# A vision tower's head pipeline: one root operation a step, norms on ScalarE, and attention in blocks of 64 tokens

## The chip, the cores and the metric

The kernel runs as one program on one core of a Trainium2 chip. The metric is the device time of one execution in microseconds (us). Before the change it is 280.09 us, the median of three runs from 279.47 to 284.34. Tiles have 128 partitions; the core's engines work side by side, each through its own queue in order, and wait for each other by semaphores.

## The reference

2,048 tokens (128 images of 16 patches) of width 128 pass through patch embedding, attention within an image under a decay, and a mixture of 64 experts of which each token takes two.

```python
y = conv(concat([x, shifted x ...]), conv_w) + conv_b      # 16x16 patches, 4x4 per image
h = layernorm(y, 1e-3) * gamma + beta; h = h @ dense_w + dense_b
x = layernorm(h); q, k, v = x @ wq.T + bq, x @ wk.T + bk, x @ wv.T + bv   # 8 heads of 16
out[b, i] = sum_j (q_i . k_j / 4) * gamma_h ** (i - j) * v_j              # j <= i < 16
h = h + silu(x @ wg.T + bg) * out
x = layernorm(h); scores = sigmoid(x @ gate_w.T); top 2, normalized, times 2.5
pos = rank of the pair within its expert; buf[expert, pos] = x, dropped from 256 on
routed = silu(buf @ w1) * (buf @ w3) @ w2, gathered and weighted
h = h + shared expert(x) + routed
```

## The kernel before

Tokens stand in 16 tiles of 128 (NT). The head pipeline is a loop over steps i from 0 to 20, written out by hand for each engine; in step i each engine works on several tiles at once, at different depths. PE (TensorE) embeds tile i+1 (`embed`: y transposed, and y times the dense weights), transposes the normalized tile i (`turn_xn`), projects tile i-1 to q, k, values and gates (`project`), forms the scores of tile i-2 (`scores`), the value products of tile i-3 (`attend`), transposes the second norm of tile i-4 (`turn_xf`), forms its router's logits (`logits`) and counts expert places of tile i-5 (`places`). Between these stand the convolution products of the next group of four tiles, two a step up to step 10 (`conv_step`, 128x512 each).

The heads are told apart by masks: `qm` is q four times over, each copy with one head in four left in, and `kT` stands in two copies with one half of the partitions each. So one product of `kT[:, n]` with `qm` gives four heads' scores of 128 by 128 tokens; two fill the banks S0 and S1. Only tokens of one image meet, so most of each square is multiplied away by `decay` on DVE (VectorE, `decay_scores`, L848). `attend` then makes eight products with 128 weight columns and 16 columns of values.

Each tile is normalized three times: after the convolution (1), before attention (2) and before the experts (3). DVE takes mean and variance, POOL (GpSimd) adds epsilon and raises to -0.5 (`rstd`, L966 and L967, 128x1 each), and DVE applies it (L774, `norm_h` L830, `norm_h2` L838). DVE also adds the biases of values and gates (L824) and chooses the two experts (`head_steps` L745 to L768). POOL's queue further holds, for each step, the running count (`accumulate`, L974 and L975) and two indirect transfers that send the tile's rows to their slots in the expert buffer in memory (`send`, L985), which are the ones of tile i-6. ACT (ScalarE) copies from PSUM to SBUF (`evac_qk` and others), adds the q and k biases, and takes silu and tanh.

Behind the pipeline, SP loads rows of the expert buffer, PE, ACT and DVE run 17 groups of four experts' blocks, POOL and SP store them; then the shared expert for 8 pairs of tiles, while POOL gathers the results by 32 indirect transfers (L1024); DVE weights and adds them (L937).

```python
for i in range(LAST):                      # POOL's order before
    if i < NT:            rstd(i, ystat, LN_TOK, mv1, ve1, rs1, r1_ready)
    if 0 <= i - 6 < NT:   send(i - 6, 0)
    if 0 <= i - 5 < NT:   accumulate(i - 5)
    if i < NT:            rstd(i, hstat, LN, mv2, ve2, rs2, r2_ready)
    if 0 <= i - 6 < NT:   send(i - 6, 1)
    if 0 <= i - 3 < NT:   rstd(i - 3, h2stat, LN, mv3, ve3, rs3, r3_ready)
```

Of the kernel before, what the change touches and what calls it, by code (L numbers as in the profile page):

```python
# [40 lines left out]
TS = 2  # L41
# [9 lines left out]
QM = 4  # L51
NE = 64
# [9 lines left out]
BIG = 1 << 20  # L62
LN_TOK, LN = 1e-3, 1e-5
ROUTE_SCALE = 2.5
ROWS = NE * CAP + NOV * BLK
# [3 lines left out]
def constants():  # L69
# [6 lines left out]
    decay = np.zeros((P, HEADS, P), np.float32)  # L76
    for h in range(HEADS):
        decay[:, h] = np.where(keep, gam[h] ** np.maximum(j - i, 0).astype(np.float32), 0.0)
# [9 lines left out]
NC_CONST = 3 * P + 2 * NE + QM + HEADS * P  # L88


def tower(nc, xp, xe, wp, we, sq, w13, w2, vecs, rows, cst, out):
    ctx = ExitStack()
    with ctx:
# [3 lines left out]
        def sem(name):  # L97
# [35 lines left out]
        mhalf = sb("mhalf", [P, 1])  # L133
# [9 lines left out]
        x2T = sb("x2T", [P, NT, P])  # L143
        st1, st2, st3 = (sb(f"st{n}", [P, 2, 6]) for n in (1, 2, 3))
        mv1, mv2, mv3 = (sb(f"mv{n}", [P, 2, 2]) for n in (1, 2, 3))
        ve1, ve2, ve3 = (sb(f"ve{n}", [P, 2, 1]) for n in (1, 2, 3))
        rs1, rs2, rs3 = (sb(f"rs{n}", [P, 2, 1]) for n in (1, 2, 3))
        xn = sb("xn", [P, 2, P])
        xnT = sb("xnT", [P, 2, P])
        qm = sb("qm", [P, 2, QM, P])  # L150
        kT = sb("kT", [P, 2, 2, P])
        vg = sb("vg", [P, 4, 2 * P])
        ST = sb("ST", [P, 2, HEADS, P])
# [4 lines left out]
        sg = sb("sg", [P, NE])  # L158
        top = sb("top", [P, 8])
        topi = sb("topi", [P, 8], U32)  # L160
        idx = sb("idx", [P, 4, TOPK])
        OH = sb("OH", [P, 4, TOPK, NE], BF16)
        acc = sb("acc", [P, 3, NE], BF16)
        ssum = sb("ssum", [P, 1])
        srec = sb("srec", [P, 1])
        mpos = sb("mpos", [P, TOPK, NE])
        pos = sb("pos", [P, TOPK])
        over = sb("over", [P, TOPK])
        place = sb("place", [P, TOPK])
# [29 lines left out]
        bank = [ctx.enter_context(nc.psum_tensor(f"bank{n}", [P, 512], F32)) for n in range(8)]  # L199
# [11 lines left out]
        filled_tile, filled, pr_zeroed = sem("filled_tile"), sem("filled"), sem("pr_zeroed")  # L211
        spare_filled = sem("spare_filled")
        ones_set, kT_zeroed = sem("ones_set"), sem("kT_zeroed")
# [3 lines left out]
        y_ps, ystat, r1_ready, h_ready, hstat, r2_ready = (sem(n) for n in (  # L217
            "y_ps", "ystat", "r1_ready", "h_ready", "hstat", "r2_ready"))
        xn_ready, xnT_ps, xnT_ready = sem("xn_ready"), sem("xnT_ps"), sem("xnT_ready")
        qk_ps, vg_ps, qk_ready, vg_ready, g_ready = (sem(n) for n in (  # L220
            "qk_ps", "vg_ps", "qk_ready", "vg_ready", "g_ready"))
        s_ps, st_ready, av_ps, av_read, h2stat, r3_ready, h2_ready = (sem(n) for n in (
            "s_ps", "st_ready", "av_ps", "av_read", "h2stat", "r3_ready", "h2_ready"))
        xf_ready, x2T_ps, x2T_ready, lg_ps, th_ready, oh_ready = (sem(n) for n in (
            "xf_ready", "x2T_ps", "x2T_ready", "lg_ps", "th_ready", "oh_ready"))
# [42 lines left out]
        LAST = NT + 5  # L268
        FILLS = NE * CAP // P // FILLR
# [9 lines left out]
        def _(sp):  # L279
# [15 lines left out]
            sp.dma_start(C[:, 0:NC_CONST - HEADS * P], cst[:, 0:NC_CONST - HEADS * P]).then_inc(c_in, 16)  # L295
            sp.dma_start(R[:, :], rows.partition_broadcast(P)).then_inc(r_in, 16)
            load_group(1)
            sp.dma_start(decay, cst[:, NC_CONST - HEADS * P:]).then_inc(decay_in, 16)
            sp.wait_ge(filled_tile, 1)
            main = buf[0:NE * CAP].rearrange("(p r) w -> p r w", p=P)  # L300
            spare = buf[NE * CAP:].rearrange("(p r) w -> p r w", p=P)
# [74 lines left out]
        def _(pe):  # L376
# [27 lines left out]
            def turn_xn(t):  # L404
                pe.wait_ge(xn_ready, t + 1)
                if t >= 4:
                    pe.wait_ge(x2T_ready, t - 3)
                nc.tensor.transpose(TR[:, 0:P], xn[:, t % 2], ident).then_inc(xnT_ps, 1)

            def project(t):  # L410
                pe.wait_ge(xnT_ready, t + 1)
# [6 lines left out]
                nc.tensor.matmul(VG[:, 0:2 * P], xnT[:, t % 2], wvg, start=True, stop=True).then_inc(vg_ps, 1)  # L418

            def scores(t):  # L420


                pe.wait_ge(qk_ready, t + 1)
                if t >= 1:
                    pe.wait_ge(st_ready, 2 * t)
                for n, s in enumerate((S0, S1)):
                    mm = nc.tensor.matmul(s[:, :], kT[:, t % 2, n], qm[:, t % 2].rearrange("p a i -> p (a i)"),  # L427
                                          start=True, stop=True)
                mm.then_inc(s_ps, 1)

            def attend(t, n):

                if n == 0:
                    pe.wait_ge(vg_ready, t + 1)
                    if t >= 2:
                        pe.wait_ge(th_ready, t - 1)
                pe.wait_ge(st_ready, 2 * t + n + 1)
                for hh in range(n * QM, (n + 1) * QM):
                    mm = nc.tensor.matmul(O[:, hh * HD:(hh + 1) * HD], ST[:, t % 2, hh],  # L439
                                          vg[:, t % 4, hh * HD:(hh + 1) * HD], start=True, stop=True)  # L440
                if n == 1:
                    mm.then_inc(av_ps, 1)

            def places(t):

                pe.wait_ge(oh_ready, t + 1)
                if t == 0:
                    pe.wait_ge(before_ready, 1)
                    pe.wait_ge(ones_set, 1)
                if t >= 1:  # L450
                    pe.wait_ge(acc_ready, t)
                pe.wait_ge(av_read, min(t + 3, NT))
                pe.wait_ge(th_ready, t + 1)
                for k in range(TOPK):
                    mm = nc.tensor.matmul(O[:, 0:NE], before[:, :], OH[:, t % 4, k],
                                          start=(k == 0), stop=(t == 0 and k == TOPK - 1))
                if t >= 1:
                    mm = nc.tensor.matmul(O[:, 0:NE], ones[:, :], acc[:, t % 3], start=False, stop=True)
                mm.then_inc(pos_ps, 1)

            def turn_xf(t):
                pe.wait_ge(xf_ready, t + 1)
                pe.wait_ge(xnT_ready, min(t + 4, NT))
                nc.tensor.transpose(TR[:, 0:P], xrow[:, t % XR], ident).then_inc(x2T_ps, 1)

            def logits(t):
                pe.wait_ge(x2T_ready, t + 1)

                if t >= 1:
                    pe.wait_ge(pos_read, t)  # L470
                pe.wait_ge(av_read, min(t + 2, NT))
                nc.tensor.matmul(O[:, 0:NE], x2T[:, t], gw, start=True, stop=True).then_inc(lg_ps, 1)

            def shared_up(p):

                pe.wait_ge(x2T_ready, TS * (p + 1))
# [34 lines left out]
            for i in range(LAST):  # L511
                if 0 <= i - 2 < NT:
                    scores(i - 2)
                if 0 <= i - 4 < NT:
                    turn_xf(i - 4)
                if 0 <= i - 3 < NT:
                    attend(i - 3, 0)
                if 0 <= i - 1 < NT:
                    project(i - 1)
                if 0 <= i - 3 < NT:  # L520
                    attend(i - 3, 1)
                conv_step(i, 0)
                if i < NT:
# [557 lines left out]
```

## Time and profile before

| | |
|---|---|
| median of 3 runs | 280.09 us |
| profiled execution | 275.83 us, its span 274.0 us |
| PE busy | 193.2 us (70%) |
| DVE busy | 154.3 us (56%) |
| POOL busy | 127.1 us (46%) |
| ACT busy | 79.5 us (29%) |
| head pipeline, first statistics to last send | 19.3 to 166.5 us |
| experts, from the first transposes | 170.8 to 217 us |
| gathers and final sums | 220.9 to 271.6 us |

The span is the time from the first to the last instruction of the program. Busy shares are means over stages with different limits; the stages are to be read by themselves.

### The profile page before, as it was taken

What the parts mean: (1) busy time and instruction counts of PE and PEld (TensorE: products, weight loads), DVE (VectorE), ACT (ScalarE), POOL (GpSimd) and SP (SyncE); (2) the same over time, 40 slices, a digit from 0 to 9 for tenths busy, and PEclk for the clock granted to TensorE, in tenths of its full rate; (3) what the DMA queues carried; (4) which work ended last, traced back from release to release, by engine and by line L of the source; (5) the groups of instructions that cost most, each with busy time, mean ns of one, the idle gap of its engine ahead of it and who ended that gap; (6) DMA issues with size and microseconds to landing.
All of it is one profiled execution on the core that took longest, in us unless ns stands there. A gap on an engine that the chain in (4) does not pass through costs nothing.

```text
span 274.0 us, 3866 instructions
## 1 busy us (share of the span) xinstructions
PE 193.2 (70%) x1048; PEld 137.4 (50%) x1048; DVE 154.3 (56%) x568; ACT 79.5 (29%) x209; POOL 127.1 (46%) x214
## 2 busy tenths in 40 slices
PE   0897999989998879986885520999999855423100
PEld 0233566755655656763565410889989633212000
DVE  2424566776877787777688478245545522110076
ACT  0032844444234543343441000444444211000000
POOL 3003323365655666555655467032231067777720
PEclk9999999999999997797997555799999999955555
DMA  6999999999996000000000004867723512221223
GB/s 251 352 381 349 422 403 417 368 387 299 269 185 127 22 19 11 22 10 19 22 23 23 15 29 122 244 198 254 229 81 96 158 46 51 54 54 48 51 81 102
DMA packets 29068, 43.12 MB, mean 157 GB/s; under 512 B 2736, under 2 KB 21232, under 8 KB 27760
## 3 DMA queue, kind: packets, MB, share of 16 engines
q1 hardware_dynamic: 26032, 35.47, 40.4%
q0 software_dynamic: 3008, 7.34, 9.2%
q8 instruction: 10, 0.16, 0.2%
q14 instruction: 18, 0.15, 0.2%
HBM read 24.71 MB, written 18.09 MB: 156 GB/s over the span
## 4 chain that ended last, share of the span: by engine, by line
PE 36%; DVE 19%; issue 19%; POOL 15%; DMA 6%; another core or an unknown queue 2%; ACT 1%; SPq 1%; DVEq 0%; POOLq 0%; ACTq 0%
PE bank L559 6%; PE bank L550 6%; POOL rs L967 6%; POOL expert_rows L985 5%; PE bank L391 4%; PE bank L542 4%; DMA X<-xp 4%; PE bank L427 4%; PE bank L439 4%; DVE h L937 3%; POOL ve L966 2%; DVE vg L824 2%; DVE xrow L838 2%; DVE mpos L798 2%
## 5 line engine op out<-in xcount | busy, mean ns | idle before, releaser
L1024 POOL DMA_INDIRECT X<-expert_rows,slots x32 | 32.0, 1001 | 22.8 <-DMA expert_rows<-ys 13.4
L985 POOL DMA_INDIRECT expert_rows<-xrow,slots x32 | 34.0, 1063 | 11.4 <-issue 7.4
L966 POOL TENSOR_SCALAR ve<-mv 128x1 f32<-128x1 f32 x48 | 9.1, 189 | 64.3 <-DVE mv L748 33.1
L439 PEld LDWEIGHTS bank<-vg,ST 128*128 128x128 f32 x256 | 34.0, 201 | 4.8 <-issue 4.1
L427 PE MATMUL bank<-qm,kT 128*128 128x512 f32 x64 | 34.9, 673 | 0.0
L391 PE MATMUL bank<-X,W 128*128 128x512 f32 x48 | 26.8, 656 | 7.9 <-DVE W L713 6.7
L439 PE MATMUL bank<-vg,ST 128*128 128x16 f32 x256 | 32.3, 260 | 0.0
L627 ACT ACTIVATE qm<-bank,bqm,C 128x128 f32<-128x128 f32 x64 | 24.1, 456 | 19.7 <-PE bank L415 19.7
L967 POOL TENSOR_TENSOR rs<-ve,mhalf 128x1 f32<-128x1 f32 x48 | 26.8, 557 | 4.0
L903 DVE TENSOR_TENSOR hT<-bank,gs 64x512 f32<-64x512 f32 x17 | 11.8, 694 | 22.6 <-ACT gs L682 22.6
L1012 POOL DMA_DIRECT2D expert_rows<-ys x12 | 9.1, 760 | 28.5 <-DVE ys L916 28.5
L848 DVE TENSOR_TENSOR ST<-bank,C 128x512 f32<-128x512 f32 x32 | 20.4, 678 | 0.4 <-PE bank L427 0.4
L559 PE MATMUL bank<-EW,hT 64*128 64x128 f32 x128 | 18.4, 284 | 0.5 <-DVE hT L903 0.4
L674 ACT ACTIVATE xbT<-bank 128x512 f32<-128x512 f32 x17 | 10.1, 597 | 28.2 <-PE bank L542 28.2
L550 PE MATMUL bank<-xbT,EW 128*128 128x128 f32 x128 | 18.0, 286 | 0.0
L427 PEld LDWEIGHTS bank<-qm,kT 128*128 128x128 f32 x64 | 12.5, 213 | 10.7 <-issue 10.4
L542 PE MATMUL bank<-C,xb 128*128 128x128 f32 x68 | 11.9, 304 | 8.3 <-DMA xb<-expert_rows 8.3
L559 PEld LDWEIGHTS bank<-EW,hT 64*128 64x128 f32 x128 | 15.4, 187 | 2.5 <-issue 0.9
L550 PEld LDWEIGHTS bank<-xbT,EW 128*128 128x128 f32 x128 | 16.4, 200 | 0.4 <-issue 0.3
L488 PE MATMUL bank<-SQ,shT 128*128 128x128 f32 x32 | 6.7, 341 | 12.3 <-DVE shT L856 10.4
L391 PEld LDWEIGHTS bank<-X,W 128*128 128x128 f32 x48 | 8.3, 206 | 13.8 <-DMA X<-xp 11.2
L856 DVE TENSOR_TENSOR shT<-bank,shg 128x256 f32<-128x256 f32 x8 | 3.4, 425 | 18.4 <-ACT shg L652 9.3
(114 smaller groups left out, 348.9 us busy)
## 6 DMA issues: line engine op xcount, KB each, us to landing
expert_rows<-EW SPq DMA_DIRECT2D x10, 1024.0 KB, 22.1
X<-xp SPq DMA_DIRECT2D x12, 512.0 KB, 14.9
xb<-expert_rows SPq DMA_DIRECT2D x16, 256.0 KB, 3.8
expert_rows<-ys POOLq DMA_DIRECT2D x12, 256.0 KB, 3.4
EW<-w SPq DMA_DIRECT2D x4, 512.0 KB, 12.6
EW<-wp SPq DMA_DIRECT2D x3, 640.0 KB, 6.9
XE<-xe SPq DMA_DIRECT2D x4, 384.0 KB, 16.8
expert_rows<-ys SPq DMA_DIRECT2D x4, 256.0 KB, 2.3
```

Source lines behind the costliest of these rows:

```text
L391: mm = nc.tensor.matmul(CONV[:, :], w, x, start=(j == 0), stop=(j == NCH + 1))
L427: mm = nc.tensor.matmul(s[:, :], kT[:, t % 2, n], qm[:, t % 2].rearrange("p a i -> p (a i)"), start=True, stop=True)
L439: mm = nc.tensor.matmul(O[:, hh * HD:(hh + 1) * HD], ST[:, t % 2, hh], vg[:, t % 4, hh * HD:(hh + 1) * HD], start=True, stop=True)
L542: mm = nc.tensor.transpose(XT[u][:, e * BLK:(e + 1) * BLK], xb[:, v, e], ident)
L550: mm = nc.tensor.matmul(GU[u][:, e * BLK:(e + 1) * BLK], w[:, e], xbT[:, u, e], start=True, stop=True)
L559: mm = nc.tensor.matmul(Y[u][:, e * P:(e + 1) * P], hT[HID:P, u, e], w[HID:P, e], start=True, stop=True)
L627: nc.scalar.activation(qm[:, t % 2, m], QK[:, 0:P], ACT.Identity, bias=bqm[:, m:m + 1], scale=head[:, m:m + 1])
L848: nc.vector.tensor_tensor(ST[:, t % 2, n * QM:(n + 1) * QM].rearrange("p a i -> p (a i)"), s[:, :], decay[:, n * 512:(n + 1) * 512], ALU.m ...
L966: own(pool.tensor_scalar(ve[:, t % 2], mv[:, t % 2, 1:2], 1.0, eps, ALU.mult, ALU.add))
L967: pool.tensor_tensor(rs[:, t % 2], ve[:, t % 2], mhalf[:, :], ALU.pow).then_inc(ready, 1)
L985: pool.indirect_dma_start(buf, bass.IndirectOffsetOnAxis(ap=slots[:, k, t:t + 1], axis=0), xrow[:, t % XR], None, bounds_check=NE * CAP - ...
L1024: pool.indirect_dma_start(pr[:, t, k], None, buf, bass.IndirectOffsetOnAxis(ap=slots[:, k, t:t + 1], axis=0), bounds_check=NE * CAP - 1, o ...
```

## The change

- **Roots.** In step i POOL takes one set of variances: norm 1 of tile i, norm 2 of tile i-1 and norm 3 of tile i-4, side by side in `MV`. One addition and one power on 128x3 serve all three; two small products give the negated mean times the root (`NM`). `rstd` stands first in POOL's step.
- **Norms on ACT.** `norm_h` and `norm_h2` become activations with pointer scale `RS` and bias `NM`. Both are transposed into one PSUM tile (`turn`) and copied out by one activation (`evac_turned`). Norm 2 comes a step later than before, and so does norm 3.
- **Biases of values and gates** become a product of PE: a matrix of ones with the bias split into three bf16 rows, made by POOL before its first root. ACT copies values and takes silu straight from PSUM.
- **Blocks of 64 tokens.** Four score products have 64 rows (half of the heads), 64 weight columns and 4 x 64 moving columns; sixteen value products have 64 rows, 64 weight columns and 16 moving ones. Scores and value products share two banks. The decay table and the product with it (one operation now) halve, and `kT` is one copy.
- **Choice and slots.** The choice works on tanh directly; sigmoid and the weights `pw` are computed for all tiles after the pipeline. The count starts at the expert's first slot, so that a place is a slot. Pairs that overflow go to a spare row, and the indirect transfers have no bounds check; POOL's clearing of `pr` goes. `send` of both choices comes in step i for tile i-5, behind `accumulate`.

PE's order inside a step changes with it. The diff, cut to its core:

```diff
+            def rstd(i):
+                if i < NT:
+                    pool.wait_ge(ystat, i + 1)
+                if 0 <= i - 1 < NT:
+                    pool.wait_ge(hstat, i)
+                if 0 <= i - 4 < NT:
+                    pool.wait_ge(h2stat, i - 3)
...
+                own(pool.tensor_tensor(VE[:, :], MV[:, b, :, 1], EPS[:, :], ALU.add))
+                own(pool.tensor_tensor(RS[:, b], VE[:, :], mhalf[:, :], ALU.pow))
+                pool.sem_inc(rs_ready, 1)
+                for k in (1, 2):
+                    ins = pool.tensor_scalar(NM[:, b, k:k + 1], MV[:, b, k, 0:1], RS[:, b, k:k + 1], -1.0,
+                                             ALU.mult, ALU.mult)
+                ins.then_inc(nm_ready, 1)
...
+            own(pool.tensor_copy(bpart[:, 0], vg_bias))
+            own(pool.tensor_tensor(brest[:, 0], vg_bias, bpart[:, 0], ALU.subtract))
+            own(pool.tensor_copy(bpart[:, 1], brest[:, 0]))
+            own(pool.tensor_tensor(brest[:, 1], brest[:, 0], bpart[:, 1], ALU.subtract))
+            own(pool.tensor_copy(bpart[:, 2], brest[:, 1]))
+            for n in range(3):
+                own(pool.tensor_copy(bvg[n * BP:n * BP + 1], bpart[n * BP:n * BP + 1, n]))
...
-                for n, s in enumerate((S0, S1)):
-                    mm = nc.tensor.matmul(s[:, :], kT[:, t % 2, n], qm[:, t % 2].rearrange("p a i -> p (a i)"),
+                for c in range(NTB):
+                    for n in range(2):
+                        rows, toks = slice(n * P // 2, (n + 1) * P // 2), slice(c * TB, (c + 1) * TB)
+                        mm = nc.tensor.matmul(S[toks, n, 0:QM * TB], kT[rows, t % 2, toks], qm[rows, t % 2, :, toks],
...
+                for hh in range(HEADS):
+                    for c in range(NTB):
+                        toks = slice(c * TB, (c + 1) * TB)
+                        mm = nc.tensor.matmul(S[toks, c, AVC + hh * HD:AVC + (hh + 1) * HD], ST[toks, t % 2, hh],
+                                              vg[toks, t % 4, hh * HD:(hh + 1) * HD], start=True, stop=True)
...
+                nc.tensor.matmul(VG[:, 0:2 * P], ones[0:3 * BP, :], bvg[0:3 * BP, :], start=False, stop=True
+                                 ).then_inc(vg_ps, 1)
...
+                nc.scalar.activation(xn[:, t % 2], h[:, t], ACT.Identity, bias=NM[:, b, 1:2], scale=RS[:, b, 1:2]
+                                     ).then_inc(xn_ready, 1)
```

POOL's queue in one step of the middle, before: `ve` and `rs` are the two operations of one root, `acc` the count, and a line with DMA is a send.

```order
L985 DMA expert_rows<-xrow,slots 20480x128
L974 TENSOR_TENSOR acc<-acc,OH 128x64
L975 TENSOR_TENSOR acc<-acc,OH 128x64
L966 TENSOR_SCALAR ve<-mv 128x1
L967 TENSOR_TENSOR rs<-ve,mhalf 128x1
L985 DMA expert_rows<-xrow,slots 20480x128
L966 TENSOR_SCALAR ve<-mv 128x1
L967 TENSOR_TENSOR rs<-ve,mhalf 128x1
L966 TENSOR_SCALAR ve<-mv 128x1
L967 TENSOR_TENSOR rs<-ve,mhalf 128x1
```

The same place of POOL's queue in the changed kernel:

```order
L1004 TENSOR_TENSOR VE<-MV,EPS 128x3
L1005 TENSOR_TENSOR RS<-VE,mhalf 128x3
L1008 TENSOR_SCALAR NM<-MV,RS 128x1 x2
L1017 TENSOR_TENSOR acc<-acc,OH 128x64
L1018 TENSOR_TENSOR acc<-acc,OH 128x64
L1029 DMA expert_rows<-xrow,slots 20608x128 x2
```

Three roots that stood between the sends are one at the head of the step, and both sends stand at its end.

PE's queue in step 10, before. S0 and S1 are banks of PSUM and read as bank; L427 is scores, L439 value products, L391 convolution, L408 and L464 the transposes, L401 and L402 the embedding.

```order
L427 MATMUL bank<-qm,kT 128x512 x2
L464 MATMUL bank<-C,xrow 128x128
L439 MATMUL bank<-vg,ST 128x16 x4
L414 MATMUL bank<-xnT,SQ 128x128
L415 MATMUL bank<-xnT,SQ 128x128
L418 MATMUL bank<-SQ,xnT 128x256
L439 MATMUL bank<-vg,ST 128x16 x4
L391 MATMUL bank<-XE,WE 128x512
L408 MATMUL bank<-C,xn 128x128
L455 MATMUL bank<-OH,before 128x64 x2
L458 MATMUL bank<-acc,ones 128x64
```

PE's queue in step 10 of the changed kernel, up to the bias product (L450), behind which stand one convolution product and the embedding:

```order
L474 MATMUL scores<-vg,ST 64x16 x16
L409 MATMUL bank<-XE,WE 128x512
L488 MATMUL bank<-OH,before 128x64 x2
L489 MATMUL bank<-acc,ones 128x64
L431 MATMUL bank<-C,xrow 128x128
L434 MATMUL bank<-C,xn 128x128
L463 MATMUL scores<-qm,kT 64x256 x4
L493 MATMUL bank<-SQ,xT 128x64
L441 MATMUL bank<-xT,SQ 128x128
L442 MATMUL bank<-xT,SQ 128x128
L449 MATMUL bank<-SQ,xT 128x256
L450 MATMUL bank<-bvg,ones 128x256
```

The value products, one convolution product and the places moved ahead of the transposes; scores, logits and projections moved behind them.

## Rows read from the trace of the kernel before

**Rows 1.** Windows: length; busy us of the engines (instructions); granted clock; DMA share; GB/s

```profile
86.20:94.30 8.10, 7.41 (x42) 4.89 (x41) 6.13 (x28) 3.19 (x10) 5.02 (x10) 1.00 0.09 27
102.40:110.50 8.10, 7.53 (x36) 5.06 (x36) 6.17 (x28) 3.09 (x10) 5.02 (x10) 0.75 0.05 17
```

**Rows 2.** Chain that ended last: start us, us, what; one early step

```profile
33.79 1.72 PE bank L427 x4
35.51 0.80 PE bank L439 x8
36.84 0.43 PE bank L418 x2
37.28 0.80 PE bank L439 x8
38.08 0.95 PE bank L391 x2
39.47 0.86 PE bank L391 x2
40.33 1.72 PE bank L427 x4
```

**Rows 3.** Timeline, step 10: start us, us, engine, line, operation [idle before <-releaser]

```profile
88.16 0.29 DVE L742 BATCH_NORM_STATS2 st<-bank 128x6 f32<-128x128 f32 x1
...
89.83 1.06 POOL L985 DMA_INDIRECT expert_rows<-xrow,slots  x1 [0.24 <-issue]
...
90.55 1.50 ACT L627 ACTIVATE qm<-bank,bqm,C 128x128 f32<-128x128 f32 x4 [1.06 <-PE bank L415]
...
91.71 0.19 POOL L966 TENSOR_SCALAR ve<-mv 128x1 f32<-128x1 f32 x1
...
91.98 0.57 POOL L967 TENSOR_TENSOR rs<-ve,mhalf 128x1 f32<-128x1 f32 x1
92.58 0.35 DVE L830 TENSOR_SCALAR xn<-h,mv,rs 128x128 f32<-128x128 f32 x1 [0.69 <-POOL rs L967]
92.77 1.09 POOL L985 DMA_INDIRECT expert_rows<-xrow,slots  x1 [0.22 <-issue]
...
92.98 0.33 PE L408 MATMUL bank<-C,xn 128*128 128x128 f32 x1 [0.28 <-DVE xn L830]
...
96.27 0.29 DVE L742 BATCH_NORM_STATS2 st<-bank 128x6 f32<-128x128 f32 x1
...
97.92 1.06 POOL L985 DMA_INDIRECT expert_rows<-xrow,slots  x1 [0.24 <-issue]
```

**Rows 4.** Timeline: last statistics of y, last send, first expert transposes

```profile
128.73 0.29 DVE L742 BATCH_NORM_STATS2 st<-bank 128x6 f32<-128x128 f32 x1
...
165.49 0.97 POOL L985 DMA_INDIRECT expert_rows<-xrow,slots  x1 [0.30 <-issue]
...
170.75 1.97 PE L542 MATMUL bank<-C,xb 128*128 128x128 f32 x8 [8.34 <-DMA xb<-expert_rows]
```

**Rows 5.** Groups by line: count | busy us, mean ns of one | idle before, releasers

```profile
L1024 POOL DMA_INDIRECT X<-expert_rows,slots x32 | 32.0, 1001 | 22.8 <-DMA expert_rows<-ys 13.4 <-issue 9.4
L966 POOL TENSOR_SCALAR ve<-mv 128x1 f32<-128x1 f32 x48 | 9.1, 189 | 64.3 <-DVE mv L748 33.1 <-DVE mv L815 24.9 <-DVE mv L781 5.4
L974 POOL TENSOR_TENSOR acc<-acc,OH 128x64 bf16<-128x64 bf16 x16 | 5.0, 311 | 2.5 <-DVE OH L764 2.2
```

**Rows 6.** Timeline, start of the pipeline

```profile
18.30 0.29 DVE L727 TENSOR_TENSOR cvec<-bank,R 128x128 f32<-128x128 f32 x1 [0.47 <-PE bank L498]
...
19.25 0.30 DVE L742 BATCH_NORM_STATS2 st<-bank 128x6 f32<-128x128 f32 x1 [0.66 <-PE bank L402]
...
19.87 0.18 POOL L966 TENSOR_SCALAR ve<-mv 128x1 f32<-128x1 f32 x1 [16.58 <-DVE mv L748]
```

**Rows 7.** The page's first line

```profile
span 274.0 us, 3866 instructions
```

**Rows 8.** Timeline, DVE's last sum of the shared layer

```profile
260.01 0.42 DVE L862 TENSOR_TENSOR h<-bank,h 128x256 f32<-128x256 f32 x1 [6.97 <-issue]
```

More of the change, by code:

```diff
@@ L51 @@
 QM = 4
+BP = 32
+TB = 64
+NTB = P // TB
+AVC = QM * TB
 NE = 64
@@ L75, in constants @@
     keep = (j // T == i // T) & (j >= i)
-    decay = np.zeros((P, HEADS, P), np.float32)
+    full = np.zeros((P, HEADS, P), np.float32)
     for h in range(HEADS):
-        decay[:, h] = np.where(keep, gam[h] ** np.maximum(j - i, 0).astype(np.float32), 0.0)
+        full[:, h] = np.where(keep, gam[h] ** np.maximum(j - i, 0).astype(np.float32), 0.0)
+    decay = np.concatenate([full[c:c + TB, :, c:c + TB] for c in range(0, P, TB)])
     decay *= np.float32(HD ** -0.5)
@@ L197, in tower @@
             "p (t k d) -> p t k d", t=NT, k=TOPK)
-        bank = [ctx.enter_context(nc.psum_tensor(f"bank{n}", [P, 512], F32)) for n in range(8)]
+        bank = [ctx.enter_context(nc.psum_tensor(f"bank{n}", [P, 512], F32)) for n in range(5)]
+        S = ctx.enter_context(nc.psum_tensor("scores", [P, 2, 512], F32))
+        bank += [S[:, 0], S[:, 1], ctx.enter_context(nc.psum_tensor("bank7", [P, 512], F32))]
         CONV, A, TR, QK, VG, S0, S1, O = bank
@@ L449, in places, with logits @@
                     pe.wait_ge(ones_set, 1)
[L450 to L467, printed above, removed]
+                pe.wait_ge(acc_ready, t + 1)
                 if t >= 1:
                     pe.wait_ge(pos_read, t)
-                pe.wait_ge(av_read, min(t + 2, NT))
-                nc.tensor.matmul(O[:, 0:NE], x2T[:, t], gw, start=True, stop=True).then_inc(lg_ps, 1)
+                for k in range(TOPK):
+                    nc.tensor.matmul(O[:, 0:NE], before[:, :], OH[:, t % 4, k], start=(k == 0), stop=False)
+                nc.tensor.matmul(O[:, 0:NE], ones[:, :], acc[:, t % 3], start=False, stop=True).then_inc(pos_ps, 1)
+            def logits(t):
+                pe.wait_ge(xT_ready, turns(t + 4))
+                nc.tensor.matmul(TR[:, 0:NE], x2T[:, t], gw, start=True, stop=True).then_inc(lg_ps, 1)
             def shared_up(p):
-                pe.wait_ge(x2T_ready, TS * (p + 1))
+                pe.wait_ge(xT_ready, turns(TS * (p + 1) + 3))
                 if p == 0:
@@ L511, in _ @@
             for i in range(LAST):
+                if 0 <= i - 3 < NT:
+                    attend(i - 3)
+                conv_step(i, 0)
+                if 0 <= i - 5 < NT:
+                    places(i - 5)
+                if FIRST2 <= i <= LAST2:
+                    turn(i)
                 if 0 <= i - 2 < NT:
@@ L645, in tanhs @@
                     act.wait_ge(oh_ready, t - 1)
[L646 removed]
+                nc.scalar.activation(th[:, t % 2], TR[:, 0:NE], ACT.Tanh, scale=0.5).then_inc(th_ready, 1)
             def shared_gate(p):
```

440 lines of the change are left out of this document (216 added, 224 removed).

## The prediction

> **What bounds the kernel now.** I read the windows first, then the chain, then one step of the head pipeline in the timeline. In the head pipeline no engine is full: in the 8.10 us of one late step PE is busy 7.41, DVE 6.13 and POOL 5.02 [rows 1]. The reader is to see two regimes. Early, before tokens are sent to the experts, a step takes 40.33 - 33.79 = 6.54 us, and the chain runs through PE alone: two score products 1.72 together, eight value products of one tile in two halves of 0.80, q, k, value and gate projections 0.96, two convolution products of 0.95 and 0.86, and 0.44 between these for a transpose and the next embedding [rows 2]. Later the step is 96.27 - 88.16 = 8.11 us and the same five steps later still 8.1 (128.73 - 88.16 over 5) [rows 3, 4]. There POOL and DVE pass the turn to each other: POOL issues a send at 89.83, starts a root at 91.71, DVE normalises at 92.58, POOL sends again at 92.77, and the next first send is at 97.92 [rows 3]. Three roots of 0.57 us, each with its own round trip to DVE, and two sends share one queue that works in order.
>
> Behind the head stand three stages that this change hardly touches: last send (165.49), first expert transposes (170.75), the shared layer, and 32 gathers that POOL issues one after another, 1.00 us each [rows 4, 5]. So all that is won in the head arrives at the end unless a later stage takes it.
>
> **The change, step by step.** Count a step from the moment PE has finished embedding tile i. The new code makes one ring, passed once a step:
> 1. DVE statistics and the way to POOL: 19.87 - 19.25 = 0.62, with the first hand-over 0.65 [rows 6].
> 2. POOL: the variance sum 0.27 (91.71 to 91.98), one root on 128x3, and two small products for the negated means, 0.30 by the 189 ns of L966 [rows 3, 5]. The trace has the root on 128x1 only. Below: 0.57, if its cost is all fixed. Above: the 189 ns of a plain operation plus three times the other 0.38, 1.33. I take 0.9. Sum 1.47.
> 3. ACT: two norms with pointer scale and bias, as qm is: four of those take 1.50, so 0.37 and then 0.46, with the hand-over 0.87 [rows 3, 5].
> 4. PE: two transposes, 0.33 as L408 plus a second of 0.11 [rows 3]: 0.45. The copy by ACT hides under the scores.
> 5. Scores: four products of 64 rows x 64 columns, 256 tokens wide, in place of two of 512. One of width 256 takes 0.43 [rows 2]. End to end they are 1.72, just as now; side by side, which no row shows, 0.43. I take 0.9, between.
> 6. Logits 0.1, q and k 0.44, values 0.43, the new bias product 0.1, a convolution product 0.86, the next embedding 0.35 of those 0.44 [rows 2]. Changes of shape between products: 0.15, an estimate from the 0.09 by which L391 at 38.08 is longer than at 39.47 [rows 2].
> Ring: 0.65 + 1.47 + 0.87 + 0.45 + 0.9 + 2.28 + 0.15 = 6.75 us; without convolution (steps 11 on) 5.9.
>
> What else PE does in a step (attention times values, one convolution product, places) fits into its wait of some 3.1 us for points 1 to 3, if the value products stay near 1.7. They become 16 small ones, twice as many, each with a quarter of the weights. Now eight instructions take 0.80, 0.10 each [rows 2]. There are 32 afterwards: 3.2 us at 0.10, 1.6 if 64 weight columns load in half the time, 0.8 if pairs overlap too. I take 1.7.
>
> The second ring is POOL's. A tile's slots are written some 4.4 us after the step begins: 1.8 until the value products are there, then eight dependent DVE operations of about 0.32. The sends follow, 2 x 1.30: 1.00 busy and 9.4 us of gaps over 31 gathers, 0.30 each [rows 5]. Only then does the next root start. That ring is passed in two steps: (6.1 + 7.1) / 2 = 6.6, and (5.25 + 7.1) / 2 = 6.2 late. DVE is busy 6.13 now [rows 1]; it loses two norms of 0.35, a bias sum, one of two decay products and five small operations, and gains half a gate product: some 4.3 busy, 5.1 with the gaps between dependent ones. ACT is busy 3.19 and gains about 0.4. Neither bounds. So a step is 6.75 with convolution and 6.2 without.
>
> **The start** gets longer. POOL must split the bias into three parts before its first root: after 18.3 (R is there, [rows 6]) five operations on 128x256 and three on 1x256. The nearest rows are 311 ns for 128x64 and 189 for 128x1; that gives 0.67 at width 256 for two inputs, 0.4 or more for one. With hand-overs 4.4 to 6.0; I take 5.0. POOL's first variance sum then starts at 23.3, not at 19.87 [rows 6]. Then y of step 1 comes at 25.5, step 2 at 30.6, step 3 at 36.8, step 5 at 49.7.
>
> **The sum.** Step 11 starts at 49.7 + 6 x 6.75 = 90.2 (96.27 now [rows 3]), step 15 at 90.2 + 4 x 6.2 = 115.0 (now 128.73 [rows 4]): 13.7 less. From there to the end of the last send it is 37.7 now (165.49 + 0.97). Afterwards: step 18 at +17.2; value products at half clock 3.0; gate, sum, statistics 1.6; last norm, transposes, logits and tanh 7.3, with POOL's two sends of tile 13 in front; choosing 1.1, places and slots 2.0, two sends 2.6: 34.8 in all, 2.9 less. TensorE's clock takes some back: in one step the granted clock was 0.75, that is, half of the time at 1.2 GHz [rows 1]. PE's 2.9 us on the late ring double there; for a fifth of six steps I subtract 2.5. Gain 13.7 + 2.9 - 2.5 = 14.1. Against the profiled execution's span of 274.0 [rows 7] that is 259.9; it took 275.8 in all, and the median of the runs is 280.1, 4.3 above it. I predict 280.1 - 14.1: **266.0 us**.
>
> The bounds check of the indirect transfers goes too. No row prices it; the queue that issues 32 gathers at 1.30 each could gain up to the gap of 0.30 each, 9.6, or nothing. I take nothing: even a faster queue would find DVE's last shared sum at 260.01 in front of the 32 final additions [rows 8]. POOL's clearing of pr goes too; it lies beside the loads of the experts' rows now.
>
> **A rule against the trace.** The Trainium skill (TensorEngine Tiling (Array Packing), Key Properties) says that different tiles of the array load and multiply in parallel, and that changing the tiling mode drains the engine. By the first, scores are near 0.45 and the sum is about 260; by the second each of some four changes of mode a step costs something. No run here shows either yet.
>
> **Rivals.**
> *Pieces overlap and the root is nearly fixed.* Scores 0.45, value products 0.8, root 0.6. The ring falls to 6.0 and 5.2, but DVE (5.1 and waits) and the sends (about 5.9) hold it near 6.0. Gain 21, 259 us. For it: the pieces lie on disjoint rows and columns. Against: other waits of about the same length stand behind.
> *The root scales with its width.* 1.33: 0.43 more a step over 15 steps, 273 us. For it: 0.38 of the 0.57 is above a plain operation.
> *Slower: small pieces cost as much as whole ones.* Value products 3.2 instead of 1.7, of which 0.35 hides, scores 1.72 and a drain at each change of shape: 1.9 to 2.3 more a step. Step 11 comes near 103, step 15 near 137, at half clock worse: 290 us. It decides from 1.3 us more a step than I take. For it: 0.10 an instruction with only 16 columns is all weights and overhead.
> *The head gains, the tail takes it.* The shared layer waits for PE with ever longer gaps (6.97 us before 260.01 [rows 8]) which nothing in the rows explains. If they move, some 5 us either way: 271 or 262.
>
> **Chances.** My forecast 0.45 (262 to 271), overlapping pieces 0.2, wide root 0.13, tail shift 0.13, slower 0.09. A measurement of this kernel can tell about 2%, 5.6 us, from no change. Faster by over 2%: 0.82; within 2%: 0.1, from the wide root together with serial scores; slower 0.08. The range takes in the overlapping pieces and the wide root: 257 to 276.
>
> **What would show it.** Right: y statistics on DVE 6.2 to 6.8 apart in the middle; POOL's root on 128x3 near 0.9; its first root after 23; last send ending near 150; first expert transpose near 155; from there the same 103 us. Wrong: value products of 32 instructions over 2.5 us, PE busy without a gap, statistics over 7.5 apart, or a tail that is not 53 us from the first gather.

## The result, and the profile after

The changed kernel is slower: 291.24 us against 280.35 us, median of ten runs each; ratio 1.046, 95% interval 1.037 to 1.054. Runs of one kernel differ (the kernel before: 275.70 to 288.46 us), the longer ones at a lower granted clock, and every measured ratio below compares only runs within 1.5% of the fastest of their kernel. The forecast was 266.0 (257 to 276). The profiled executions are 288.94 and 275.83 us.

The page of the changed kernel: first line, TensorE's row of tenths, its granted clock.

```profile
span 287.1 us, 4421 instructions
PE   0967588988888877888885223999999554112100
PEclk9997998657999997567575555899999999655555
```

The windows of the changed kernel (columns as in [rows 1]):

```profile
40.00:60.00 20.00, 16.98 (x128) 9.64 (x128) 10.33 (x39) 7.71 (x23) 4.90 (x13) 0.80 1.01 395
...
80.00:100.00 20.00, 16.78 (x178) 10.64 (x177) 13.78 (x60) 9.78 (x32) 11.82 (x24) 1.00 0.35 63
...
120.00:140.00 20.00, 15.12 (x134) 10.20 (x132) 13.07 (x54) 8.42 (x25) 10.59 (x22) 0.67 0.05 15
```

and of the kernel before:

```profile
40.00:60.00 20.00, 19.53 (x106) 13.34 (x104) 14.55 (x60) 8.76 (x27) 8.57 (x22) 1.00 1.01 399
...
120.00:140.00 20.00, 16.52 (x95) 11.88 (x93) 15.29 (x69) 7.67 (x24) 12.08 (x24) 0.91 0.06 18
```

The number to read is the third from the end, the clock (the share of its full speed that TensorE was granted): it fell from 1.00 to 0.80 and from 0.91 to 0.67. From 40 to 160 us the mean is 0.76 after and 0.90 before.

One step of the changed kernel at the full clock (timeline), for [rows 2, 3]:

```profile
80.95 0.30 DVE L781 BATCH_NORM_STATS2 stats<-bank 128x6 f32<-128x128 f32 x1 [1.80 <-PE bank L420]
...
81.82 0.89 POOL L1005 TENSOR_TENSOR RS<-VE,mhalf 128x3 f32<-128x3 f32 x1
...
83.47 0.49 ACT L658 ACTIVATE xrow<-h,NM,RS 128x128 f32<-128x128 f32 x1 [2.16 <-POOL NM L1008]
...
84.11 0.30 PE L431 MATMUL bank<-C,xrow 128*128 128x128 f32 x1 [1.01 <-ACT xrow L658]
...
84.40 0.33 PE L434 MATMUL bank<-C,xn 128*128 128x128 f32 x1
84.66 0.66 PE L463 MATMUL scores<-qm,kT 64*64 64x256 f32 x8
...
87.86 1.11 PE L474 MATMUL scores<-vg,ST 64*64 64x16 f32 x32
...
87.97 0.30 DVE L781 BATCH_NORM_STATS2 stats<-bank 128x6 f32<-128x128 f32 x1 [1.80 <-issue]
```

That step is 7.02 us (8.10 before). The same operations forty microseconds later, at half the clock:

```profile
118.39 0.30 DVE L781 BATCH_NORM_STATS2 stats<-bank 128x6 f32<-128x128 f32 x1 [2.56 <-PE bank L420]
```

```profile
122.22 1.13 PE L463 MATMUL scores<-qm,kT 64*64 64x256 f32 x8
```

Steps there take 7.8 to 8.4 us. The clock was low early as well. These are the statistics of two steps that follow the one at 45.38:

```profile
55.35 0.30 DVE L781 BATCH_NORM_STATS2 stats<-bank 128x6 f32<-128x128 f32 x1 [4.27 <-PE bank L420]
...
65.37 0.30 DVE L781 BATCH_NORM_STATS2 stats<-bank 128x6 f32<-128x128 f32 x1 [4.27 <-PE bank L420]
```

Both steps take 10.0 us, at a mean clock of 0.66 and 0.67; the scores take 1.13 us in each (49.19 and 59.20). Step 5, forecast at 49.7, is the one at 55.35. The last statistics of y come at 134.49, against 128.73 [rows 4] and 115.0 forecast.

The tail, VectorE's sums of the shared layer and the start of the final additions, for [rows 8]:

```profile
239.40 0.42 DVE L863 TENSOR_TENSOR h<-bank,h 128x256 f32<-128x256 f32 x1 [0.81 <-issue]
244.63 0.42 DVE L863 TENSOR_TENSOR h<-bank,h 128x256 f32<-128x256 f32 x1 [2.68 <-remote]
260.75 0.42 DVE L863 TENSOR_TENSOR h<-bank,h 128x256 f32<-128x256 f32 x1 [7.56 <-remote]
272.72 0.42 DVE L863 TENSOR_TENSOR h<-bank,h 128x256 f32<-128x256 f32 x1 [2.03 <-PE bank L509]
275.44 9.49 DVE L952 SCALAR_TENSOR_TENSOR h<-X,pw,h 128x128 f32<-128x128 f32 x32 [2.30 <-issue]
```

A pair of tiles should take 3.35 us, as the first five do; the last three are 1.9, 12.8 and 8.6 us late, 23.3 in all. From its first product (223.17) to the final additions the shared layer takes 52.3 us; before it was 216.89 to 262.34, 45.5 us. I call this its stretch below. So the 13.1 us between the two spans are 6.3 in front of the shared layer (its first product at 223.17 for 216.89) and 6.8 in the stretch, whose code on TensorE, ScalarE and VectorE is unchanged.

### The profile page after: what moved, and what is told of

Its sections match the earlier page's. It is cut to its first block, busy times and chain, and to the rows that moved or that the text cites. A ratio compares the mean times of both kernels' runs of the same rounds, so it can differ in the third digit from the quotient of the medians.

```text
span 287.1 us, 4421 instructions
## 1 busy us (share of the span) xinstructions
PE 187.5 (65%) x1385; PEld 130.2 (45%) x1385; DVE 128.5 (45%) x446; ACT 86.6 (30%) x228; POOL 120.0 (42%) x208
## 4 chain that ended last, share of the span: by engine, by line
PE 40%; issue 18%; DVE 13%; POOL 9%; another core or an unknown queue 7%; DMA 7%; ACT 3%; SPq 2%; DVEq 1%; POOLq 0%; ACTq 0%
PE bank L567 6%; DMA X<-xp 5%; POOL RS L1005 4%; PE bank L409 4%; PE scores L463 3%; PE bank L576 3%; PE scores L576 3%; PE bank L449 3%; DVE h L952 3%; PE bank L559 2%; PE bank L493 2%; PE bank L441 2%; ACT xrow L658 2%; POOL NM L1008 2%
## 5 line engine op out<-in xcount | busy, mean ns | idle before, releaser
L781 DVE BATCH_NORM_STATS2 stats<-bank 128x6 f32<-128x128 f32 x16 | 4.8, 299 | 37.1 <-PE bank L420 31.7
L474 PE MATMUL scores<-vg,ST 64*64 64x16 f32 x512 | 20.4, 220 | 0.3 <-DVE ST L849 0.3
L431 PE MATMUL bank<-C,xrow 128*128 128x128 f32 x16 | 5.9, 368 | 22.5 <-ACT xrow L658 22.5
L474 PEld LDWEIGHTS scores<-vg,ST 64*64 64x64 f32 x512 | 18.9, 153 | 3.5 <-issue 2.5
L658 ACT ACTIVATE xrow<-h,NM,RS 128x128 f32<-128x128 f32 x16 | 7.9, 492 | 38.0 <-POOL NM L1008 38.0
L1004 POOL TENSOR_TENSOR VE<-MV,EPS 128x3 f32<-128x3 f32 x20 | 3.9, 194 | 35.8 <-DVE MV L783 35.6
L1005 POOL TENSOR_TENSOR RS<-VE,mhalf 128x3 f32<-128x3 f32 x20 | 17.7, 883 | 1.6
L409 PEld LDWEIGHTS bank<-X,W 128*128 128x128 f32 x48 | 9.4, 232 | 16.8 <-DMA X<-xp 11.3
L509 PEld LDWEIGHTS bank<-SQ,shT 128*128 128x128 f32 x32 | 5.0, 223 | 23.4 <-DVE shT L857 22.1
L463 PE MATMUL scores<-qm,kT 64*64 64x256 f32 x128 | 14.8, 546 | 0.0
L503 PE MATMUL bank<-xT,SQ 128*128 128x256 f32 x16 | 5.9, 454 | 12.4 <-issue 9.9
```

What stands on the lines that cost most here:

```text
L409: mm = nc.tensor.matmul(CONV[:, :], w, x, start=(j == 0), stop=(j == NCH + 1))
L463: mm = nc.tensor.matmul(S[toks, n, 0:QM * TB], kT[rows, t % 2, toks], qm[rows, t % 2, :, toks], start=True, stop=True)
L474: mm = nc.tensor.matmul(S[toks, c, AVC + hh * HD:AVC + (hh + 1) * HD], ST[toks, t % 2, hh], vg[toks, t % 4, hh * HD:(hh + 1) * HD], start= ...
L509: mm = nc.tensor.matmul(SH1[:, n * P:(n + 1) * P], shT[:, n], s2, start=True, stop=True)
L658: nc.scalar.activation(xrow[:, t % XR], h[:, t], ACT.Identity, bias=NM[:, b, 2:3], scale=RS[:, b, 2:3]).then_inc(xf_ready, 1)
L1005: own(pool.tensor_tensor(RS[:, b], VE[:, :], mhalf[:, :], ALU.pow))
```

## Experiments

Times are medians of all runs; the ratio is of the runs chosen as said above, so it need not be their quotient. Where the comparison gave an interval it stands in brackets. "Kernel before" was measured anew with each set of runs. "y15" is the start of the last statistics of y, "clock" the mean granted clock from 40 to 160 us; both, and the stretch, from the profiled execution.

| run | us | kernel before | ratio | clock | y15 | stretch |
|---|---|---|---|---|---|---|
| before | 280.35 | | | 0.90 | 128.73 | 45.5 |
| changed | 291.24 | 280.35 | 1.046 [1.037, 1.054] | 0.76 | 134.49 | 52.3 |
| e1 | 278.03 | 279.71 | 1.016 | 0.89 | 123.69 | 51.8 |
| e2 | 301.24 | 279.71 | 1.092 | 0.86 | 145.65 | 52.7 |
| e3 | 279.65 | 279.71 | 1.022 | 0.77 | 137.10 | 6 pairs |
| e4 | 275.74 | 279.71 | 1.007 | 0.67 | 127.52 | 46.8 |
| e5 | 277.52 | 274.18 | 1.009 [0.998, 1.020] | 0.77 | 134.25 | 37.9 |
| e6 | 279.39 | 274.18 | 1.018 [1.007, 1.029] | 0.90 | 131.24 | 37.5 |
| e7 | 288.71 | 274.18 | 1.050 [1.039, 1.061] | 0.77 | 134.39 | 51.9 |
| e8 | 267.27 | 274.18 | 0.976 [0.968, 0.983] | 0.95 | 127.21 | 6 pairs |
| e9 | 269.78 | 278.02 | 0.980 [0.969, 0.991] | 0.95 | 124.06 | 43.6 |
| e10 | 293.37 | 278.02 | 1.051 | 0.80 | 134.78 | 52.6 |
| e11 | 277.94 | 278.02 | 1.010 [0.998, 1.022] | 0.89 | 129.25 | 46.7 |
| e12 | 295.79 | 278.42 | 1.044 | 0.79 | 133.70 | 53.3 |
| e13 | 263.07 | 278.42 | 0.950 [0.932, 0.968] | 0.95 | 120.43 | 6 pairs |
| e14 | 264.30 | 278.42 | 0.953 [0.940, 0.965] | 0.95 | 123.23 | 6 pairs |
| e15 | 282.26 | 277.16 | 1.038 | 0.78 | 135.92 | 29.0 |

Ratios without brackets have no interval and are rough: in e1 to e4 and e15 they rest on one run of the kernel before (273.76 and 271.84), in e12 on one run of the kernel measured (288.01), in e10 on two. "6 pairs" are kernels with two of the eight pairs done earlier.

### TensorE's clock: e1, and the control e6

e1, in the changed kernel:

```diff
 def turn(i):
     ...
+    for _ in range(2):
+        nc.tensor.matmul(TR[:, 2 * P:4 * P], ident, SQ[:, 0:2 * P], start=True, stop=True)
     if f:
         pe.wait_ge(xf_ready, i - 3)
```

> The changed kernel with two extra TensorE products of 128x256 (into an unused part of the transposes' bank, result never read) in each step of the head, just before TensorE waits for the normalised tiles. Clock theory: the loss in the head comes from TensorE waiting serially and being granted half its clock; the fillers cost 0.6 us of idle time a step at the full clock, the granted clock of 40 to 160 us goes from 0.6-0.8 to 0.9-1.0, the mean step of the head from 7.7 to 7.1-7.3 us, and the time falls by 8 to 12 us to 279-283. Ring theory: the new ring of a step is simply longer than forecast whatever the clock; the step stays at 7.7 or grows by the fillers' 0.6 us, and the time is 291-300.

Its windows:

```profile
40.00:60.00 20.00, 19.78 (x189) 12.52 (x188) 11.65 (x45) 9.85 (x31) 4.41 (x11) 1.00 1.01 396
...
120.00:140.00 20.00, 16.58 (x174) 11.62 (x174) 11.89 (x50) 11.23 (x34) 13.37 (x27) 0.83 0.07 22
```

13 us faster than the changed kernel (278.03 for 291.24; 11.3 by the spans) by doing more. The clock is 1.00 from 20 to 60 us and from 80 to 120. The steps without convolution, from 98 us on, take 6.25 to 6.47 us (7.8 to 8.4 in the changed kernel); step 5 comes at 50.69 instead of 55.35; the steps at 80 us stay 7.0, since the products lie in TensorE's wait for ScalarE:

```profile
85.81 1.11 PE L431 MATMUL bank<-SQ,C 128*128 128x256 f32 x4
87.00 0.33 PE L434 MATMUL bank<-C,xrow 128*128 128x128 f32 x1
```

y15 is 10.8 us earlier and the stretch still 51.8: the clock theory holds, and the tail is another matter. Of the 10.8 us, 4.1 are there at 80 us (76.82 for 80.95; 1.5 of them from the start, by step 1) and the other 6.7 come behind 98 us, where the changed kernel's clock was low again; between, where it was full, nothing is gained.

e6 puts the same two products ahead of the transpose of the normalised tile in the kernel before, behind waits until the bank that they write is free.

> Control: the kernel before with the same two extra TensorE products of 128x256 a step, ahead of the transpose of the normalised tile. It ran at the full clock up to 100 us and mostly after, and its steps are bound by TensorE's order: the clock theory expects no gain, a loss of 0 to 0.6 us a step less what 100 to 160 us give back: 278-286. If fillers help any kernel whatever its clock, it falls by 5 or more, to below 275.

It is 1.8% slower, at the same clock of 0.90: extra products are no help in themselves. In the profiled execution the shared layer begins 9.2 us later than before (226.14 for 216.89), and its stretch is 8.0 us shorter (37.5 for 45.5), for which no row gives a cause; so in this execution the products cost the head more than the ratio says.

### Which part of the change: e2, e4, e11

e2 takes the small blocks back (keys in two padded halves, scores 2 x 128x512, eight value products, two decay products).

> The changed kernel with the scores and products with the values back in whole tiles of 128 tokens (keys in two zero-padded halves, two VectorE products of 128x512 a step), everything else as changed. If the small blocks are a real gain that the clock takes away: 1.2 us more for the scores and 0.8 us for the values at the full clock, but the clock stays at 1.00 to 100 us and above 0.85 after, so that the step is 8.3-8.8 us against a mean of 7.7, and the time 297-305. If the blocks cost what they save (theory: half clock eats all), the time is within 2% of 291. If the blocks are themselves what made it slower, under 285.

It is about 3% slower than the changed kernel (301.24 for 291.24), at a higher clock. At clock 1.00 its step is 8.06 us (82.44, 90.50, 98.56), the changed kernel's 7.0 to 7.1. So the blocks are worth 1 us a step there.

e4 puts only the blocks into the kernel before:

```diff
-for n, s in enumerate((S0, S1)):
-    matmul(s[:, :], kT[:, t % 2, n], qm[:, t % 2] ...)
+for c in range(NTB):
+    for n in range(2):
+        matmul(S[toks, n, 0:QM * TB], kT[rows, t % 2, toks], qm[rows, t % 2, :, toks] ...)
```

> The kernel before with only the blocks of 64 tokens (scores and products with the values; keys in one tile; one VectorE product a step), the rest as before. If the middle of the head is bound by TensorE's work at a full clock, the step falls from 8.1 by up to 2.0 us to 6.1-6.8, the time by 10 to 20 us to 260-270. Clock theory: with 2 us less work TensorE waits, its granted clock falls below 0.9 in the head, and the step stays at 7.5-8.5 us: 273-283.

No difference from the kernel before is shown: the median is 1.4% lower, and 0.7% higher than the one run that the ratio rests on. The clock falls to 0.50 from 100 us on, and yet the step stays: 102.98, 111.16, 119.34, 127.52, that is 8.18 us. e11 adds the extra products to e4.

> The kernel before with the small blocks and the extra TensorE products (two of 128x256 a step, four in the steps without convolution). It lacks the one root operation a step and the norms on ScalarE. With the blocks alone the ratio was 0.986 and the clock half from 100 us on. If the blocks' 2 us a step are there to be had at the full clock, the step falls from 8.1 to 6.5-7.2 us and the time to 258-266. If the old order of the other engines holds it at 8 us, the time is within 2% of before.

At clock 1.00 its step is 8.1 us (78.51, 86.60), no shorter than at half. The old ring of three roots and two sends between them takes 8.1 us whatever TensorE does; [rows 3] showed that ring, and it hides the clock. Each half of the change alone leaves a step at 8.1. Both together give 7.1 at the full clock. They also put TensorE into the ring that every step must pass, where its clock counts: that is read from the timelines and from e1, no run tests it by itself.

### The tail: e3, e5, e10, e12, e15

e3 computes the first two pairs of the shared layer between head and experts.

> The changed kernel with the first two of the shared layer's eight pairs of tiles computed between the head and the experts instead of after them. Tail theory: the last 32 row fetches end at about 267 us and the shared layer, stalled three times for about 6 us beside them, only lets the last additions begin at 275.4; with two pairs (6.7 us) done earlier the last additions begin right behind the last fetch, and the time falls by 5 to 8 us to 283-286. Other theory: the stalls last as long as the fetches run, whatever is queued (the last pair is let go only behind the last fetch), and the time stays within 2 us of 291.

4% faster than the changed kernel (279.65 for 291.24). From the first row fetch to the end it is 231.71 to 279.6, 47.9 us, against 59.6 in the changed kernel (227.50 to 287.1). Its six pairs are late by 7.0 us together, the eight of the changed kernel by 23.3. e5 gives the fetches their check back:

```diff
 pool.indirect_dma_start(pr[:, t, k], None, buf,
-    bass.IndirectOffsetOnAxis(ap=slots[:, k, t:t + 1], axis=0))
+    bass.IndirectOffsetOnAxis(ap=slots[:, k, t:t + 1], axis=0),
+    bounds_check=ROWS - 1, oob_is_err=False)
```

> The changed kernel with the bounds check given back to the 32 row fetches of the tail alone. In the two profiles of kernels with the old code the stretch from the first product of the shared layer to the last additions is 45.5 and 46.8 us, in three profiles of the new code 51.8 to 52.7. Theory that the quicker fetches (pitch 1.25 for 1.30 us) are what stalls the shared layer: with the check the stretch is 45-48 us and the time 284-287. Rival (the check has nothing to do with it): stretch 51-54 us, time 290-293 (the fetches themselves 1.6 us longer, hidden).

The groups of the fetches, changed kernel and e5:

```profile
L1056 POOL DMA_INDIRECT X<-expert_rows,slots x32 | 30.3, 947 | 23.1 <-DMA expert_rows<-ys 13.6 <-issue 9.4
```

```profile
L1056 POOL DMA_INDIRECT X<-expert_rows,slots x32 | 32.3, 1009 | 22.9 <-DMA expert_rows<-ys 13.4 <-issue 9.5
```

Slower fetches by 62 ns each, a shorter stretch by 14.4 us, and a ratio of 1.009 for 1.046. e7 below, measured beside e5 without the check, has a stretch of 51.9 us and a ratio of 1.050. Over all runs with eight pairs in the tail, the stretch is 51.8 to 53.3 where the check is gone and no long pause stands, and 37.5 to 46.8 where it is there. The second group is wide: 43.6 to 46.8 us where the mean pitch (from one fetch to the next) is 1.305 to 1.308 us, 37.5 and 37.9 in e6 and e5, where it is 1.317 and 1.314. Is it the check or the pace? e10 puts a wait that is always satisfied ahead of each fetch, e12 a write of 128x3.

> The changed kernel with one more wait, on a signal that came long before, ahead of each of the 32 row fetches, without a bounds check. Theory that it is the pace of the fetches that stalls the shared layer: pitch 1.30 us or a little more instead of 1.25, the stretch to the last pair of the shared layer falls from 52 to under 46 us, and the ratio to the kernel before falls from 1.046 to 1.01-1.02. Rival, that it is the check itself (other descriptors): pitch 1.30, stretch 51-53 us, ratio 1.04-1.05.

> The changed kernel with a small GpSimd write (128x3, into a tile that nothing reads any more) ahead of each of the 32 row fetches, no bounds check: the wait tried before cost nothing and left the pitch at 1.255 us. This must make the pitch 1.30 us or more. If it is the pace of the fetches that stalls the shared layer, the stretch from its first product to the start of the last additions falls from 52 us to 37-47 as with the check; the fetches end later by 32 times what the pitch grows. If it is the check itself, the stretch stays at 51-53 us.

Neither tells. Both vanished in the 0.30 us between fetches: pitch 1.255 and 1.261 us (1.252 without them), stretch 52.6 and 53.3. e15 takes a write that can't hide.

```diff
+pool.memset(EW[:, 0, n:n + 2], 0.0)
 pool.indirect_dma_start(
```

> The changed kernel with a GpSimd write of 128x256 ahead of each of the 32 row fetches (into experts' weights that are no longer read), no bounds check. The write of 128x3 took 0.12 us and lay inside the 0.30 us between two fetches: pitch 1.26. This one should take 0.3 us or more and make the pitch 1.4-1.6 us, the last fetch later by 5 to 10 us. Pace theory: the shared layer's last pair is added within 47 us of its first product (52-53 without a pause). Check theory: still 51 us or more. The time itself is bound by the late fetches in either case: 286-298.

```profile
227.46 1.04 POOL L1058 DMA_INDIRECT X<-expert_rows,slots  x1 [0.46 <-issue]
228.50 0.33 POOL L1057 MEMSET EW<- 128x256 f32 x1
229.00 0.98 POOL L1058 DMA_INDIRECT X<-expert_rows,slots  x1 [0.17 <-issue]
...
246.38 0.42 DVE L863 TENSOR_TENSOR h<-bank,h 128x256 f32<-128x256 f32 x1 [0.81 <-PE bank L509]
249.74 0.42 DVE L863 TENSOR_TENSOR h<-bank,h 128x256 f32<-128x256 f32 x1 [0.80 <-PE bank L509]
252.47 4.79 DVE L952 SCALAR_TENSOR_TENSOR h<-X,pw,h 128x128 f32<-128x128 f32 x16 [2.30 <-issue]
```

Without any check, at a pitch of 1.45 us, no pair stalls: all eight are 3.35 us apart, the stretch is 29.0 us, half of the final additions lie beside the fetches, and the span is 280.0, though the last fetch starts at 272.48 instead of 266.31. So a slower pace alone is enough to end the stalls, and the check is not needed for it. That the pace is also what the check changes, from 1.25 to 1.31 us, fits and is not shown: no run without the check stood between 1.26 and 1.45.

The stalls themselves are late starts on ScalarE and VectorE. In the changed kernel:

```profile
252.35 0.38 ACT L691 ACTIVATE shg<-bank 128x256 f32<-128x256 f32 x1 [10.85 <-remote]
269.85 0.38 ACT L691 ACTIVATE shg<-bank 128x256 f32<-128x256 f32 x1 [17.12 <-remote]
```

TensorE had ended the products that these read at 246.30 and 263.37, 6.05 and 6.48 us earlier. Why signals between the engines come so late while GpSimd fetches at 1.25 us is not shown by any row.

### The causes together: e9, e8

e9 has the extra products (four in steps without convolution) and the check on the fetches.

> The changed kernel with the extra TensorE products (two of 128x256 a step, four in the steps without convolution) and with the bounds check on the 32 row fetches. If clock (13 us where it was given back alone) and fetches (3.6% or some 10 us where they were) are two causes that add, the time is 266-272, the stretch from the first product of the shared layer to the last additions of its last pair 36-46 us, and the granted clock above 0.95 from 80 to 140 us. If they overlap, 275-280.

0.980 from 1.046. e8 has the extra products and the two early pairs.

> The changed kernel with both helps: two extra products of 128x256 a step (four in the steps without convolution) and the first two pairs of the shared layer ahead of the experts. If clock and tail are separate losses they add: 278.0 less 8 to 12 us, that is 266-270, with the granted clock above 0.9 up to 150 us. If they are the same loss (the experts and the shared layer run into the same fetches anyway), 275-279.

0.976. Clock and tail are two losses that add, as far as single profiled executions tell. By spans: 287.1 less e1's 11.3 and e5's 11.5 is 264.3, and e9's is 265.7; less e1's 11.3 and e3's 7.5 it is 268.3, and e8's is 266.3. (e1 had two extra products in the steps without convolution, e8 and e9 have four.)

### The first scatter and the start: e7, e13, e14

In every kernel with the new order and the first scatter in step 5, GpSimd stood before that scatter (the send of the first tile's rows), with the next root queued behind it; in the changed kernel

```profile
62.84 1.24 POOL L1029 DMA_INDIRECT expert_rows<-xrow,slots  x1 [4.36 <-issue]
```

though the slots were written at 59.01 and the row at 47.86. The code waits there for the filling of the expert buffer too, but its transfers were issued by 27.6 and landed within 23.6 us. In the changed kernel itself this wait cost that step nothing: the step (55.35 to 65.37, 10.02 us) is as long as the one before it (9.97), which has no scatter, since TensorE at half the clock took as long. At the full clock it does cost: in e1 the step from 57.70 to 69.81 takes 12.1 us for 7.0. The kernels of the old order did not wait:

```profile
56.87 1.23 POOL L985 DMA_INDIRECT expert_rows<-xrow,slots  x1 [0.44 <-issue]
```

That is the kernel before. Its scatters have the bounds check and the new ones have not; no run gave it back to them. e7 loads the experts' weights later.

> The changed kernel with the loads of the experts' weights held back until the first two tiles have their rows placed (about 69 us instead of 43). In the four profiles of the new code GpSimd stands 3.8 to 5.5 us before its first scatter, with the row numbers and the row long there, while the DMA engines are busy without a gap up to 68 us. Theory that this wait comes from the crowded DMA engines (instructions of GpSimd fetched behind the weights): the wait falls under 1.5 us, the step of 10 us there under 8, the time by 3 to 5 us to 286-288. Rival (first use of a scatter costs this by itself): wait unchanged, time 290-293.

The wait was 2.8 us, but the ratio did not move (1.050 for 1.046). e13 is e8 with the scatter of tile 0 one step later:

```diff
 rstd(i)
+for k in range(TOPK if i == 6 else 0):
+    send(0, k)
 accumulate(i - 5)
-for k in range(TOPK):
+for k in range(TOPK if i > 5 else 0):
     send(i - 5, k)
```

> The kernel with the extra products (two a step, four in those without convolution) and two shared pairs ahead, and the first tile's two scatters one step later, behind the next root. There the step around the first scatter was 13.8 us against 7.0 beside it, GpSimd standing 5.7 us before the scatter with the root queued behind. If that wait is bound to the scatter and not to the time, it comes after the root now and is hidden by the 3.5-4.7 us that GpSimd is idle in a step: that step falls to 7-9 us, the ratio to the kernel before from 0.976 to 0.955-0.965. If the wait sits in the next steps instead, the ratio stays at 0.97-0.98.

```profile
59.11 0.86 POOL L1019 TENSOR_TENSOR RS<-VE,mhalf 128x3 f32<-128x3 f32 x1
60.18 0.50 POOL L1022 TENSOR_SCALAR NM<-MV,RS 128x1 f32<-128x1 f32 x2 [0.21 <-POOL RS L1019]
61.20 1.24 POOL L1043 DMA_INDIRECT expert_rows<-xrow,slots  x1 [0.51 <-issue]
```

The scatter starts when it did in e8 (61.54), but the root is ahead of it and the step is 7.0 us instead of 13.8. y15 comes 6.8 us earlier than in e8. Ratio 0.950, the fastest kernel here. What held the first scatter is open. e14 also moves the split of the bias behind the first root.

> The same as the run before it, and the split of the values' bias (eight GpSimd operations, 18.4 to 22.6 us) moved behind the first root. The first root then starts at 19.9 instead of 22.7 us; the second tile's statistics at 21.9-23 instead of 24.8. If the start is a loss of its own, the time falls by another 1.5 to 2.8 us; if the second root now waits for the split, by nothing.

The first variance sum starts at 19.61, not 22.73, and the second tile's statistics at 23.69, but the third's only at 34.09; no gain.

## Why the prediction was wrong

- **Unit prices.** Right or better, at the full clock. Root on 128x3: 0.88 (0.9 taken). Scores 0.66 (0.9). Value products 1.11 for 32 instructions (1.7). Norms 0.49 each, first variance sum at 22.73 (23.3). Pieces side by side (0.43) were the nearer bound for the scores than end to end (1.72), and 16 small value products take 1.11 us where eight whole ones took 1.60 [rows 2]. The Trainium skill (TensorEngine Tiling (Array Packing), Key Properties) states that different tiles can load and multiply in parallel; these rows agree. It also states that a change of the tiling mode drains the engine. No row here shows a gap for it: the transpose at 84.40 takes 0.33 us, and the scores start at 84.66.
- **The ring.** 7.02 to 7.12 us at the full clock against 6.75, and 6.45 without convolution against 6.2. Right within 0.4.
- **The clock, the first failed step.** "for a fifth of six steps I subtract 2.5": the term was mis-sized. Its own figures, 2.9 us a step for a fifth of six steps, give 3.5; the runs give some four times the 2.5. e1 shows 11 to 13 us between this clock and 0.89, 10.8 of them at y15. The sum also put the low clock on the late steps alone, but the clock was at 0.66 already between 45 and 55 us: step 5 came at 55.35 for the 49.7 forecast, and at 50.69 in e1. I had taken the clock of the old program as given, though each saving I booked on TensorE was idle time for it, and the new ring passes through TensorE.
- **The bounds check, the second failed step.** It "could gain up to the gap of 0.30 each, 9.6, or nothing. I take nothing". The bound below excluded a loss. The shared layer's stretch grew by 6.8 us, and the tail from the first gather from the 53 us of the prediction's own sign to 59.6; giving the check back made the stretch 14.4 us shorter and brought the ratio from 1.046 to 1.009.
- **The tail rival** (5 us either way, a chance of 0.13) named the right place and the right stall in [rows 8]; it happened together with the clock, and I summed no case with both.
- **Small pieces as dear as whole ones**, the rival that gave 290, is refuted by 0.66 and 1.11. The time was near its number by other causes.
- **Not foreseen:** GpSimd's wait before the first scatter. The sends came to stand in front of the root, and I priced the queue only in steady state. The low clock hid the wait in the changed kernel; with the clock given back in e1 it makes a step 5.1 us longer, which is more than half of the 8.7 us by which y15 still misses the 115.0 forecast (123.69).
- With the extra products, two early pairs and the late first scatter the changed kernel reaches 0.950, the ratio that was forecast (266.0 over 280.1). The shorter step was there, and the clock, the tail and the first scatter took its gain. That the two ratios are equal is in part luck: the early pairs are a change to the tail that the forecast did not have, and y15 is 120.43 there, not 115.0.

## What to carry to other kernels

Before booking time saved on TensorE, ask whether TensorE then waits in the ring that sets the pace; if so, price the ring at the half clock too, and try cheap products in the wait. A faster transfer queue can lose time as well as gain it: look at what runs beside it. When a ring is rebuilt, try each half alone: two halves that each give nothing can give a microsecond a step together.

## What the hardware showed that I had not expected

- Two extra products of 128x256 a step, whose result nothing reads, raised the mean granted clock from 0.76 to 0.89 in the changed kernel, and its steps that had the full clock stayed at 7.0 us. In the kernel before they raised nothing and cost 1.8%.
- Row fetches and the work beside them: without the bounds check, at a pitch of 1.25 to 1.26 us, the stretch is 51.8 to 53.3 us; with it, at 1.305 to 1.317, 37.5 to 46.8; without it, but at 1.45, 29.0. The stalls begin some 15 us after the first fetch (227.50, then the sum at 244.63 is the first late one).
- A GpSimd wait or a write of 0.12 us between two fetches left the pitch at 1.255 and 1.261 us (1.252 without): it fits into the gap of 0.30.
- The first scatter started between 59.3 and 65.7 us in the kernels of the new order that have it in step 5, 2.8 to 5.8 us after GpSimd was free, and 0.44 us after it in the kernel before.
